# First layer of a four-layer graph network: masks on GpSimd, adjacency tiles turned in natural order, coefficients first on VectorE, industry steps three apart

### What does this kernel compute?

```python
h = x @ W
s = leaky_relu(h @ a_node, 0.2)
alpha = softmax(where(H.T[None] > 0, s[:, None, :], NEG), axis=-1)
agg = einsum('ben,bnf->bef', alpha, h)
beta = sigmoid((h @ a_gn)[:, None, :] + (agg @ a_ge)[:, :, None])
all_he = beta[..., None] * h[:, None, :, :] + (1.0 - beta[..., None]) * agg[:, :, None, :]
deg = maximum(adj.sum(-1), 1.0)[:, None]
industry = einsum('nm,bmf->bnf', adj / deg, x @ W_ind)
all_he = elu(all_he)
he = elu(agg)
attn_scores = lambda f: tanh(f @ fcW + fcb) @ av
coefs1 = softmax(where(H[None] > 0, attn_scores(he)[:, None, :], NEG), axis=-1)
g = einsum('bne,benf->bnf', coefs1, all_he)
pair = stack([industry, g], axis=2)
coefs2 = softmax(attn_scores(pair), axis=-1)
out = einsum('bnk,bnkf->bnf', coefs2, pair)
```

### Which lines change?

The masks of all eight tiles move to GpSimd, behind its small copies and ahead of its additions. The tiles are turned in the order 0 to 7, and each untie copy follows in that order; where they stand among the other work changes, and tile 7 goes into another PSUM tensor. VectorE takes the sum and inverse of the coefficients before the first `zc`, and `share` and the second `zc` later. ScalarE makes its first copy of the coefficients ahead of the first relu. The industry products stand three steps apart (steps 5, 8, ... 26), and four idle products are put ahead of the mask transposes on TensorE.

```diff
--- before.py
+++ after.py
@@ -38,6 +38,7 @@
     E = H.shape[1]
     PAIRS = E // 2
     LAG = 3
+    APART = 3
     ps_a, ps_b, ps_c, ps_d = (ctx.enter_context(nc.psum_tensor(f"l0_ps_{n}", [P, N], F32)) for n in "abcd")
     halves = [slice(q * HALF, (q + 1) * HALF) for q in range(2)]
     flat = lambda t: t.rearrange("p c f -> p (c f)")
@@ -77,8 +78,7 @@
     rows_of = [slice(q * F, (q + 1) * F) for q in range(2)]
     selector = lambda s: flat(sel[:, s])
     by_rows = lambda t: t.rearrange("p (j m n) -> p m j n", j=2, n=F)
-    turned_into = (ps_a, ps_b, ps_a, ps_b, ps_c, ps_c, ps_c, ps_d)
-    TURNS = (0, 1, 2, 4, 7, 3, 6, 5)
+    turned_into = (ps_a, ps_b, ps_a, ps_b, ps_c, ps_c, ps_c, ps_c)
     w_st, both_st = flat(w_hl[:, 0:2]), flat(w_hl[:, 1:3])
     sums, agg_ps, agg_turned, u_ps, se_ps = (ps_d[:, c] for c in (
         slice(HALF, HALF + F + 1), slice(HALF, HALF + F), slice(0, E), slice(HALF + P, HALF + P + E), slice(P, P + E)))
@@ -93,7 +93,7 @@
              "si si_out g d sg sg_out diff wt base dw res res_t added ones_set")
     S = {n: nc.alloc_semaphore(f"l0_{n}") for n in names.split()}
     S_in = [nc.alloc_semaphore(f"l0_adj_in{i}") for i in range(TPH)]
-    untied = lambda k: ("untied", TURNS.index(k) + 1)
+    untied = lambda k: ("untied", k + 1)
 
     with nc.Block() as block:
         @block.sync
@@ -155,6 +155,10 @@
             nc.gpsimd.tensor_copy(av_rep[:], av_col[:].broadcast_to([P, P])).then_inc(S["spread"], 1)
             nc.gpsimd.tensor_scalar(av_neg[:], av_col[:].broadcast_to([P, P]), -1.0, None, ALU.mult)\
                 .then_inc(S["spread"], 1)
+            for k in range(NT):
+                pool.wait_ge(S_in[k // 2], 16)
+                nc.gpsimd.tensor_scalar(mask[:, k, :], pairs[:, k, :], 0.0, MASKED, ALU.is_equal, ALU.mult)\
+                    .then_inc(S["masked"], 1)
             for s in range(PAIRS):
                 pool.wait_ge(S["ex_done"], s + 1)
                 nc.gpsimd.tensor_tensor(r[s % 4][:], r[s % 4][:], ex[s % 2][:], ALU.add).then_inc(S["t_done"], 1)
@@ -214,6 +218,7 @@
             keep_busy(ps_d[:, 0:P], 10)
             after("w_in", 4 * 16)
             nc.tensor.transpose(ps_b[0:F, 0:P], w_in[:, 0, :], ident[:]).then_inc(S["w_turned"], 1)
+            keep_busy(ps_d[:, 0:P], 4)
             after("hmask")
             for k in range(NT):
                 last = nc.tensor.transpose(ps_d[0:E, k * P:(k + 1) * P], mask_rows[:, k, :], ident[:])
@@ -246,17 +251,17 @@
             for k in range(NT):
                 last = nc.tensor.transpose(ps_d[:, k * E:(k + 1) * E], al[:, k * P:(k + 1) * P], ident[0:E, 0:E])
             last.then_inc(S["al_turned"], 1)
-            after("xw_out")
-            turn_rows(0, ("hn_out", 1))
             after("al_out")
             after("hn_out")
             after("const", 8)
             for k in range(NT):
                 last = each_half(sums, al_t[:, k, :], (h_n[:, k, :], h_n[:, k, :]), start=(k == 0), stop=(k == NT - 1))
             last.then_inc(S["agg"], 1)
-            turn_rows(1, ("ht_out", 1))
+            after("xw_out")
+            turn_rows(0, ("hn_out", 1))
             after("agg_d")
             nc.tensor.transpose(agg_turned, flat(agg_d[0:E]), ident[0:E, 0:E]).then_inc(S["agg_back"], 1)
+            turn_rows(1, ("ht_out", 1))
             after("late_in", 5 * 16)
             after("he_done")
             nc.tensor.matmul(u_ps, fcw[0:F], he[:], start=True, stop=True).then_inc(S["ut"], 1)
@@ -265,27 +270,27 @@
             after("spread", 3)
             nc.tensor.matmul(se_ps, av_rep[:], u_t[:], start=True, stop=True).then_inc(S["se"], 1)
             turn_rows(2, untied(0))
-            turn_rows(4, ("tanh_b", 2))
-            turn_rows(7, ("lc", 1))
             turn_rows(3, untied(1))
             after("blo", 2)
             after("selectors", 2)
             after(*untied(2))
             b_in(0)
-            turn_rows(6, untied(4))
+            turn_rows(4, ("tanh_b", 2))
             after(*untied(3))
             b_in(1)
-            after(*untied(7))
+            after("lc")
             after("c_n")
             for k in range(NT):
                 last = nc.tensor.transpose(ps_d[:, k * P:(k + 1) * P], flat(c_n[:, k]), ident[:])
             last.then_inc(S["c_turned"], 1)
+            turn_rows(5, untied(4))
             after("zc_done")
             b_in(2)
+            turn_rows(6, untied(5))
 
             for s in range(2, PAIRS + LAG + 1):
                 if s == LAG:
-                    turn_rows(5, untied(6))
+                    turn_rows(7, untied(6))
                     after("chi", 2)
                 if LAG <= s < PAIRS + LAG:
                     after("u_done", s - LAG) if s > LAG else after("clo", 2)
@@ -295,15 +300,15 @@
                     b_in(s + 1)
                 if s == LAG + 1:
                     after("split", 2)
-                    after(*untied(5))
+                    after(*untied(7))
                     each_half(ps_c[:, halves[1]], ones[0:E, 0:F], [split[0:E, c] for c in halves], start=True,
                               stop=True).then_inc(S["bsum"], 1)
                     each_half(ps_c[:, halves[0]], agg_d[E:P, 0, :], [split[E:P, c] for c in halves], start=True,
                               stop=False).then_inc(S["lin"], 1)
                 if s == LAG + 2:
                     after("hlin", 2)
-                if LAG + 2 <= s < LAG + 2 + NT:
-                    industry(s - LAG - 2)
+                if s >= LAG + 2 and (s - LAG - 2) % APART == 0 and (s - LAG - 2) // APART < NT:
+                    industry((s - LAG - 2) // APART)
                 if s == PAIRS - LAG:
 
                     after("ind_out")
@@ -353,10 +358,6 @@
             tt, ts, stt = nc.vector.tensor_tensor, nc.vector.tensor_scalar, nc.vector.scalar_tensor_tensor
             after = lambda name, count=1: dve.wait_ge(S[name], count)
 
-            def mask_of(k):
-                dve.wait_ge(S_in[k // 2], 16)
-                ts(mask[:, k, :], pairs[:, k, :], 0.0, MASKED, ALU.is_equal, ALU.mult).then_inc(S["masked"], 1)
-
             def mask_members():
                 after("h_in", 16)
                 ts(mask_rows[:], h_rows[:], 0.0, MASKED, ALU.is_le, ALU.mult).then_inc(S["hmask"], 1)
@@ -387,12 +388,8 @@
             after("hn")
             nc.vector.tensor_copy(xw[:], ps_a[:].rearrange("p (k c f) -> p k c f", c=2, f=F)[:, :, 1, :])\
                 .then_inc(S["xw_out"], 1)
-            mask_of(0)
             after("al_turned")
             nc.vector.tensor_copy(flat(al_t[:]), ps_d[:, 0:NT * E]).then_inc(S["al_out"], 1)
-            for k in range(1, 3):
-                mask_of(k)
-
             after("agg")
             nc.vector.reciprocal(agg_inv[:], ps_d[:, HALF + F:HALF + F + 1]).then_inc(S["agg_inv"], 1)
             after("agg_inv")
@@ -403,7 +400,6 @@
                                            op0=ALU.mult, op1=ALU.add, accum_out=age_raw[:]).then_inc(S["age_raw"], 1)
             after("age_raw")
             ts(age[:], age_raw[:], agg_inv[:, 0:1], 0.5, ALU.mult, ALU.mult).then_inc(S["age"], 1)
-            mask_of(3)
             after("he_ex")
             ts(he_e[:], he_e[:], 1.0, -1.0, ALU.min, ALU.add).then_inc(S["he_min"], 1)
             after("he_min")
@@ -429,11 +425,6 @@
             for q, c in enumerate(halves):
                 after("bhi", q + 1)
                 tt(bhl[F:P, c], beta[F:P, c], bhl[F:P, c].bitcast(F32), ALU.subtract).then_inc(S["blo"], 1)
-            after("beta", 2)
-            ts(share[:], share[:], sign[:, 0:1], 0.5, ALU.mult, ALU.add).then_inc(S["shared"], 1)
-            after("ht_out")
-            after("agg2", 4)
-            zc_step(0)
             after("lce")
             nc.vector.tensor_reduce(lc_stat[:, 1, :], lc[:], AX.X, ALU.add).then_inc(S["lcsum"], 1)
             after("lcsum")
@@ -442,14 +433,18 @@
             twice = [P, NT, 2, E]
             tt(c_n, lc[:].unsqueeze(2).broadcast_to(twice),
                lc_stat[:, 2, :].unsqueeze(2).unsqueeze(3).broadcast_to(twice), ALU.mult).then_inc(S["c_n"], 1)
-            zc_step(1)
-            mask_of(4)
+            after("ht_out")
+            after("agg2", 4)
+            zc_step(0)
+            after("beta", 2)
+            ts(share[:], share[:], sign[:, 0:1], 0.5, ALU.mult, ALU.add).then_inc(S["shared"], 1)
 
             after("c_turned")
             after("shared")
             for q in (1, 0):
                 c = halves[q]
                 if q == 0:
+                    zc_step(1)
                     after("chi", 1)
                 tt(split[:, c], ps_d[:, c], share[:, c], ALU.mult).then_inc(S["split"], 1)
             for q, c in enumerate(halves):
@@ -488,8 +483,6 @@
             ts(res, res, 0.5, None, ALU.mult).then_inc(S["d"], 1)
             after("d", 2)
             tt(base, ind[:], res, ALU.add).then_inc(S["base"], 1)
-            for k in range(5, NT):
-                mask_of(k)
             after("base")
             after("wt")
```

(21 more changed lines are left out.)

### What did one profiled run look like?

One profiled execution on the slowest core, in us unless ns is written; L12 is line 12 of the kernel. 1 busy time (PEld: TensorE's weight loads), 2 busy tenths in 40 slices (PEclk: granted clock), 3 DMA queues, 4 the chain that ended last, 5 costly groups with the idle time before them and its releaser, 6 DMA issues.

```text
span 441.6 us, 7856 instructions; the slowest of 8 cores (437.3 to 441.6 us)
## 1 busy us (share of the span) xinstructions
PE 387.6 (88%) x3058; PEld 189.9 (43%) x3058; DVE 312.9 (71%) x572; ACT 306.9 (70%) x474; POOL 164.4 (37%) x140
## 2 busy tenths in 40 slices
PE   6874999989895789999999999999997899689684
PEld 5653333333341343444444444444442465356453
DVE  4669778999947599667777767777423865685683
ACT  4567888998833498686768686768543855965783
POOL 3202787899942065343344343444300001000003
PEclk9958799999997799999999999999999999799888
DMA  5780000000000000000000000000000000000001
GB/s 132 228 165 5 1 1 0 0 1 0 0 3 1 0 1 1 1 1 1 2 1 1 0 2 1 1 1 1 0 2 0 2 1 0 1 1 2 0 2 24
DMA packets 9332, 6.56 MB, mean 15 GB/s; under 512 B 7120, under 2 KB 8272, under 8 KB 9296
## 3 DMA queue, kind: packets, MB, share of 16 engines
q1 hardware_dynamic: 9296, 6.07, 5.8%
HBM read 5.81 MB, written 0.26 MB: 14 GB/s over the span
## 4 chain that ended last, share of the span: by engine, by line
PE 46%; DVE 13%; ACT 6%; issue 3%; DVEq 0%; POOL 0%
PE bank L699 11%; PE bank L850 10%; PE bank L672 8%; DVE l_prob L644 6%; PE bank L711 3%; PE bank L1449 3%; DVE l_pt L691 2%; ACT l_prob L1610 2%; ACT l_prob L1616 2%; PE bank L1434 2%; PE bank L882 2%; PE bank L1408 1%; PE bank L910 1%; PE bank L843 1%; PE bank L867 1%
## 5 line engine op out<-in xcount | busy, mean ns | idle before, releaser
L662 POOL TENSOR_SCALAR l_prob<-l_prob,l_rowinv 128x1024 f32<-128x1024 f32 x64 | 71.7, 1121 | 107.7 <-DVE l_rowinv L658 107.6
L651 ACT ACTIVATE l_prob<-l_prob,l_negmax 128x1024 f32<-128x1024 f32 x72 | 83.0, 1152 | 22.3 <-DVE l_negmax L644 21.4
L644 DVE CUSTOM_DVE_ANT_0 l_prob<-bank,mask 128x1024 f32<-128x1024 f32 x72 | 87.7, 1219 | 15.0 <-PE bank L850 14.0
L160 POOL TENSOR_TENSOR l_r<-l_r,l_ex 128x1024 f32<-128x1024 f32 x32 | 75.9, 2393 | 33.2 <-ACT l_ex L532 33.1
L691 DVE COPY l_pt<-bank 128x512 f32<-128x512 f32 x72 | 48.9, 679 | 37.5 <-PE bank L672 37.5
L850 PE MATMUL bank<-y,xt 64*128 64x512 f32 x256 | 71.5, 631 | 1.4 <-DVE y L990 1.0
L672 PEld LDWEIGHTS bank<-ident,l_prob 64*128 64x128 f32 x1152 | 42.8, 138 | 61.1 <-issue 47.0
L684 ACT ACTIVATE l_pt<-bank 128x512 f32<-128x512 f32 x72 | 43.0, 597 | 30.6 <-PE bank L672 29.8
L672 PE MATMUL bank<-ident,l_prob 64*128 64x64 f32 x1152 | 51.1, 227 | 5.8 <-DVE l_pt L691 5.1
L699 PE MATMUL bank<-l_pt,twin 128*64 128x512 f32 x224 | 52.2, 598 | 0.0
L476 DVE TENSOR_TENSOR l_u<-l_r,l_ps_d 128x1024 f32<-128x1024 f32 x32 | 39.0, 1219 | 12.2 <-PE l_ps_d L177 8.8
(11 more groups left out here) (286 smaller groups left out, 553.5 us busy)
## 6 DMA issues: line engine op xcount, KB each, us to landing
pairs<-in_adj_dram SPq DMA_DIRECT2D x4, 1024.0 KB, 12.7
l_ww<-in_L_gnn_Wh_dram SPq DMA_DIRECT2D x2, 256.0 KB, 18.0
x<-in_x_dram SPq DMA_DIRECT2D x1, 256.0 KB, 3.3
l_r<-in_L_gnn_H_dram SPq DMA_DIRECT2D x1, 256.0 KB, 3.8
l_wo<-in_L_gnn_W_out_dram SPq DMA_DIRECT2D x1, 256.0 KB, 16.2
out_dram<-x SPq DMA_DIRECT2D x1, 192.0 KB, 2.3
l_w_in<-in_L_gnn_W_dram SPq DMA_DIRECT2D x2, 32.0 KB, 2.9
l_fcw<-in_L_gnn_fcW_dram SPq DMA_DIRECT2D x2, 32.0 KB, 6.1
```

The source lines that it names most:

```text
L160: nc.gpsimd.tensor_tensor(r[s % 4][:], r[s % 4][:], ex[s % 2][:], ALU.add).then_inc(S["t_done"], 1)
L644: self.nc.vector.tensor_tensor_reduce(out=self.prob[i % 4][:], in0=score, in1=mask, scale=-1.0, scalar=3.0e38, op0=ALU.add, op1=ALU.min, a ...
L651: self.nc.scalar.activation(self.prob[i % 4][:], self.prob[i % 4][:], ACT.Exp, bias=self.negmax[:, c], scale=-1.0, accum_out=self.rowsum[: ...
L662: self.nc.gpsimd.tensor_scalar(self.prob[i % 4][:], self.prob[i % 4][:], self.rowinv[:, i % 4:i % 4 + 1], 1.0, ALU.mult, ALU.mult).then_in ...
```

### How long did it take before?

| | us |
|---|---|
| time before, median of 3 runs | 443.05 (442.93 to 443.55) |
| the profiled execution's own time | 443.4 |
| its span, slowest core | 441.6 |
| spans of the eight cores | 437.3 to 441.6 |
| busy in the span: TensorE, VectorE, ScalarE, GpSimd | 387.6, 312.9, 306.9, 164.4 |
| first loop product on VectorE starts | 43.22 |
| last loop product on VectorE starts | 127.91 |
| last work of the first layer (VectorE, x) starts | 138.98 |

### What was predicted before the run?

It saw the first layer's 32-step loop as starting late, with eight industry steps then holding TensorE. An earlier start (3 us) plus spaced industry steps (3 us) took 6 us off 443.05, giving 437.0 us, range 433.5 to 441.5.

### Did it help?

New time over old: 1.0065, so slower.

The changed kernel takes 446.42 us (median of three runs, 445.81 to 446.62) against 442.99 us. The ratio is 1.0065 with a 95% interval of 1.0043 to 1.0088: it became slower, by about 3 us, and the forecast of 437.0 us was wrong in direction.

A forecast was written before the change was run, and what follows sets the result against it.

The forecast's parts named there:

- the price: Masks on GpSimd, first layer: about 1.12 us each, 9 us in all, done before the first addition.
- The start: Before the first layer's loop: the second addition comes about 3 us earlier, from tile 7, coefficient order and masks off VectorE.
- two more untie copies: ScalarE before the first layer's loop: two more copies ahead of the second exponential give part of the gain back.
- The industry steps: First layer's loop: eight steps at 2.98 us become about 2.5 each, 3.8 us less, counted as 3 us.
- this remainder: First layer's loop: spaced industry products mostly fit beside other engines; some gain returns through delayed spreads, so 3 us, not 3.8.
- The way to a slower kernel: First layer: GpSimd holds VectorE's small early steps, TensorE at low clock, industry delays stay: 446 us; slower given 0.08.

### Why was the prediction wrong?

**The cause of the outcome: the comparison passes on GpSimd.** The prediction priced a mask pass at 1.12 us, 9 us for eight, by a GpSimd pass of the same 1024 columns in the second layer, and had the masks done before the first addition. That step failed. A mask pass took 3.69 us on average; the eight held GpSimd for 29.25 us, from 17.43 to 46.68 us, while the first addition was ready at 35.26 us. The first loop product started at 48.0 us in place of 42.8 and the fourth 5.5 us late (59.0 against 53.5); the quicker loop gave 2.4 us back, and the last product started 3.0 us late (medians of the eight cores). Three runs show that this is the loss: the kernel before with the masks alone moved to GpSimd took 450.16 us against 444.03 us (ratio 1.0145); the changed kernel with the masks back on VectorE took 441.69 us (ratio 0.9955); and the changed kernel with the same eight passes as two multiplications, 1.02 us each, which leaves the masks unmade, took 440.48 us (ratio 0.9926) where the whole change has 1.0065. The differences agree: 1.0065 / 0.9926 is 1.0140.

**Why the price was wrong.** The row that it was taken from multiplies twice; the mask compares and multiplies. On this engine the pair of operations decides: with one form on each tile, two multiplications took 1.05 us, a multiplication and an addition 1.04 us, a comparison and a multiplication 3.65 us and min and add 3.64 us, each over 1024 columns. The output type was not the cause, since the comparison took 3.65 us into float32 as well. The trace of the kernel before had rows of the slow kind, the min and add passes of the last layer (groups of GpSimd: count, busy, mean ns of one, idle before):

```profile
L1592 POOL TENSOR_SCALAR layer_e<-layer_e 128x256 f32<-128x256 f32 x1 | 1.1, 1084 | 36.7 <-ACT layer_e L1632 36.7
L1592 POOL TENSOR_SCALAR layer_e<-layer_e 128x128 f32<-128x128 f32 x1 | 0.6, 637 | 1.4 <-ACT layer_e L1632 1.4
```

They took 1084 ns for 256 columns and 637 ns for 128. That slope, 447 ns for 128 columns, gives an estimate of about 3.8 us for 1024. These rows do not compare, so nothing there said which of the two prices the comparison has; they show that a pair of operations could cost over three times the price taken.

The Trainium skill, GPSIMD Engine Reference, section 3.1, reckons about one cycle for an element where up to two operations are done on it, and says that the present software of the engine does not reach the hardware's rate. At the 1.2 GHz of that section its rate gives an estimate of 0.9 us for 1024 columns. The trace agrees in part: two multiplications took 1.05 us, but the comparison and the multiplication, also two operations, took 3.5 times as long.

**The start: right direction, a third to somewhat over half of the size.** The prediction put the second addition 3 us earlier, with tile 7 out of the way of the beta spread, the coefficients first and the masks off VectorE. With short GpSimd passes it came 1.8 us earlier (45.0 to 43.2 us), and the second product 1.7 us earlier (47.4 to 45.7); with the masks back on VectorE the second addition came 1.1 us earlier (44.0 us; all medians of the eight cores). Two things took the rest. The first exponential started 0.9 us later (33.8 to 34.7 us, with short passes), as the new order puts the coefficients ahead of it on VectorE and ScalarE; no run isolates that step. And ScalarE, on the slowest core, was busy nearly without a gap from there to the second exponential: behind the start of the first addition it ran three untie copies, a degree and two relus (37.22 to 43.44 us). The prediction said that two more untie copies come ahead of the second exponential. That was misread: all eight stand ahead of it in both kernels, and between the first and the second exponential there are three in place of two. On some cores VectorE lost time too: with short passes the low part of beta took up to 2.86 us for its two passes and 1.29 us in the kernel before; what that cost was not isolated. With short passes and the industry steps left close together, the new order alone was worth 2.3 us on the slowest core (442.10 against 444.37 us), but about 1 us on the median core (439.05 against 440.1).

**The industry steps: right mechanism, gain put too high.** The prediction counted 3 us for taking them apart. From the fourth product to the last the loop went from 73.64 us to 71.25, so 2.4 us; the spacing alone on the kernel before was worth 1.9 us in that stretch and a ratio of 0.9966 in time. Six additions with industry products three steps apart took 15.28 us, 2.55 each, where six without took 14.84, 2.47 each, so the product does not fit wholly beside the other engines. The term that was sized wrong is this remainder: an estimate from these rows is eight steps 0.43 us shorter (2.98 to 2.55) less sixteen steps 0.08 us longer, 2.2 us.

**The way to a slower kernel was the wrong one.** The prediction gave slower a chance of 0.08 and a time of 446, from VectorE's steps being held by GpSimd's passes, a TensorE at the low clock and industry delays. The time came out by luck, for the mechanism did not. Beside the 3.64 us passes VectorE's work was held by under 1 us at a time: the two passes over the low part of beta took 1.29 us as before on four cores and 2.0 to 2.1 us on the other four, and on the slowest core the normalised coefficients took 1.81 us in place of 1.22. The granted clock was indeed 0.50 from 50 to 55 us, 1.2 GHz of TensorE's two levels, after TensorE had waited 8.42 us for VectorE's first product. But in the kernel before it was 0.50 from 40 to 50 us as well, and from the first product to the fourth the loop took 10.7 us before and 10.8 after. And the industry steps did not stay in the cadence.

The Trainium skill, SBUF — State Buffer, section "SBUF: two separate sides", says that VectorE and GpSimd take their shared port pair as an exclusive lock for a whole instruction. The kernel before agrees with it: a VectorE mask took 2.13 us beside an addition on GpSimd, and 0.69 us elsewhere. A mask pass of 3.64 us agrees in its first part alone: from 24.64 to 28.28 us GpSimd was in one, and VectorE ran two passes with two SBUF inputs inside it, from 26.26 to 27.55 us, with no loss. Over all cores of the changed kernel, of the kernel with the masks alone moved and of the one with a form for each tile, 17 such passes started within 0.65 us of the start of a long GpSimd pass and took 1.41 to 1.53 us; 30 started 1.6 us or more behind it and took 0.69 us at most. Here the measurement decides.

### What carries over to other kernels?

Price a pass for another engine by a row of that engine with the same operations, and not by one of the same shape alone; where rows of two sizes exist, take the slope. An engine that is idle 63% of the span has no room if its free stretch ends at a fixed moment: what counts is the first thing that stands behind the moved work on that engine, here an addition that was ready at 35.26 us. Where a comparison of 0/1 data goes to GpSimd, two operations of the short kind can be tried, since a multiplication and an addition took 1.04 us where the comparison and the multiplication took 3.65 us; a kernel with such masks in all eight tiles was not run.

### What did the runs show of the hardware that was not expected?

- On GpSimd a tensor_scalar with one multiplication took 3.20 us over 1024 columns, and one with two multiplications 1.05 us. Fewer operations made it three times as long.
- A GpSimd tensor_scalar pass of 3 to 4 us held VectorE's passes with two SBUF inputs only when they started near its own start: one over 512 columns took 1.41 to 1.53 us in place of 0.69 when it started up to 0.65 us behind it, and 0.69 us from 1.6 us on. VectorE's tensor_scalar passes it held near its start and near its end: one that takes 0.19 us took 0.64 when it started 0.44 us in, and 1.07 when it started 2.61 us in. VectorE's reductions took 0.69 us wherever they started. Why the hold has these parts was not tried.
- Short GpSimd passes can hurt VectorE as much as long ones: on the slowest core the two passes over the low part of beta took 2.86 us beside passes of 1.02 us, each of them starting inside one, and 1.29 us in the kernel before; the GpSimd passes became longer as well, 1.50 us each.
